# Attention values of two head groups gathered in one half bank, and the softmax shift rows moved by one DMA a half

**Profiler page.** One profiled execution on the slowest core, in us unless ns is written; L12 is line 12 of the kernel. 1 busy time (PEld: TensorE's weight loads), 2 busy tenths in 40 slices (PEclk: granted clock), 3 DMA queues, 4 the chain that ended last, 5 costly groups with the idle time before them and its releaser, 6 DMA issues.

```text
span 822.5 us, 20972 instructions
## 1 busy us (share of the span) xinstructions
PE 712.4 (87%) x5268; PEld 461.6 (56%) x5268; DVE 589.1 (72%) x2467; ACT 534.1 (65%) x1294; POOL 478.0 (58%) x784
## 2 busy tenths in 40 slices
PE   2578999999999999999999999999887699999790
PEld 1345565555555655555555555555554377777690
DVE  4367788778878887788878887888895354756651
ACT  2347777777777777777777777777766433544660
POOL 4236666666666666666666666666556587754033
PEclk9679999999999999999999999999999789999895
DMA  8222222222222222222222222222220298112020
GB/s 238 73 47 49 58 57 52 57 55 51 50 48 54 55 52 50 59 50 54 49 47 59 52 52 52 58 55 49 51 56 11 71 131 222 51 49 61 26 81 17
DMA packets 65455, 51.57 MB, mean 63 GB/s; under 512 B 12576, under 2 KB 60448, under 8 KB 65376
## 3 DMA queue, kind: packets, MB, share of 16 engines
q1 hardware_dynamic: 60384, 45.61, 24.6%
q10 hardware_dynamic: 1872, 3.80, 1.7%
q0 software_dynamic: 3120, 1.35, 0.9%
HBM read 11.24 MB, written 9.08 MB: 25 GB/s over the span
## 4 chain that ended last, share of the span: by engine, by line
PE 64%; DVE 9%; DMA 9%; issue 7%; ACT 5%; SPq 4%; POOL 1%; ACTq 0%; DVEq 0%; POOLq 0%
PE ps_s L1365 11%; PE ps_a L1350 8%; PE ps_s L1446 6%; DMA q_diag<-negT 6%; PE ps_o L1375 6%; PE ps_w L1297 5%; PE ps_w L1290 4%; PE ps_b L1392 4%; PE ps_w L1436 4%; PE ps_a L1436 3%; DVE ps_a L459 3%; PE ps_a L1349 2%; PE ps_o L1380 2%; DMA x_sb<-in_x 2%; PE ps_b L1429 2%
## 5 line engine op out<-in xcount | busy, mean ns | idle before, releaser
L459 DVE CUSTOM_DVE_ANT_0 ps_a<-ps_a,mask_sb 128x256 f32<-128x256 f32 x512 | 208.0, 448 | 106.7 <-PE ps_a L1350 94.8
L1087 ACT ACTIVATE probs<-ps_s 128x512 f32<-128x512 f32 x384 | 233.4, 609 | 77.2 <-PE ps_s L1365 75.5
L1365 PE MATMUL ps_s<-q_diag,kT 128*128 128x512 f32 x384 | 182.3, 476 | 24.3 <-DMA q_diag<-negT 16.5
L912 POOL TENSOR_SCALAR_AFFINE_SELECT probs<-probs 128x512 f32<-128x512 f32 x256 | 156.7, 636 | 67.1 <-ACT probs L1087 67.1
L1350 PE MATMUL ps_a<-k_diag,qT 128*128 128x512 f32 x384 | 184.7, 482 | 4.1 <-DVE neg_max L459 3.2
L922 POOL TENSOR_SCALAR_AFFINE_SELECT probs<-probs 128x512 f32<-128x512 f32 x128 | 85.8, 670 | 92.0 <-ACT probs L1087 90.6
L1365 PEld LDWEIGHTS ps_s<-q_diag,kT 128*128 128x128 f32 x384 | 73.0, 190 | 57.9 <-issue 46.7
L451 DVE TENSOR_REDUCE neg_max<-ps_a 128x4 f32<-128x512 f32 x128 | 87.2, 682 | 5.7 <-PE ps_a L1350 5.5
L1350 PEld LDWEIGHTS ps_a<-k_diag,qT 128*128 128x128 f32 x384 | 76.0, 198 | 20.6 <-DVE neg_max L459 18.5
L1375 PE MATMUL ps_o<-probs,v_aug 128*32 128x256 f32 x1024 | 82.2, 393 | 0.0
L1290 PE MATMUL ps_w<-w_sb,xnT 128*128 128x384 f32 x128 | 62.5, 575 | 15.0 <-ACT xnT L1036 7.5
(11 more groups left out here) (140 smaller groups left out, 1273.0 us busy)
## 6 DMA issues: line engine op xcount, KB each, us to landing
k_diag<-kT SPq DMA_DIRECT2D x256, 64.0 KB, 2.0
q_diag<-qT SPq DMA_DIRECT2D x256, 48.0 KB
x_dram<-x_sb SPq DMA_DIRECT2D x1, 4096.0 KB, 31.5
out_x<-fin SPq DMA_DIRECT2D x16, 256.0 KB, 2.3
q_diag<-negT SPq DMA_DIRECT2D x128, 8.0 KB
w_sb<-in_w SPq DMA_DIRECT2D x8, 256.0 KB, 4.7
slot_tok<-tok_id,slot_i POOLq DMA_INDIRECT x64
probs<-in_masks SPq DMA_DIRECT2D x1, 512.0 KB, 3.5
```

Source lines behind the costliest of these rows:

```text
L459: last = v.tensor_tensor_reduce(i, i, mask_sb[:, 1, 0:T], -1.0, -NEG, ALU.add, ALU.min, neg_max[:, 1, h:h + 1])
L912: last = gp.affine_select(out=d, in_=d, compare_op=ALU.is_ge, fill=zero, base=1 - a, pattern=[[0, HG], [3 - 2 * a, P]], channel_multiplier ...
L1087: s.activation(o, i, ACT.Exp, scale=SM_SCALE).then_inc(exp_done, 1)
L1365: mm(ps_s[u % 2][:], keys, q).then_inc(s_done, 1)
```

**Timings so far.**

| | before |
|---|---|
| median of 3 runs | 820.99 us (820.57 to 822.3) |
| profiled execution | 824.31 us, span 822.5 us |
| TensorE matmul (PE) busy | 712.4 us, 87% |
| VectorE (DVE) busy | 589.1 us, 72% |
| ScalarE (ACT) busy | 534.1 us, 65% |
| GpSimd (POOL) busy | 478.0 us, 58% |

**Task.**

```python
# x: (32, 256, 128); attention with 16 heads of 8, window 128, causal, rotary on q and k
def attn(query):                      # query = layernorm(x)
    q = apply_rotary((query @ Wq.T).reshape(B, T, 16, 8))
    k = apply_rotary((query @ Wk.T).reshape(B, T, 16, 8))
    v = (query @ Wv.T).reshape(B, T, 16, 8)
    scores = einsum('bhqd,bhkd->bhqk', q, k) * 8 ** -0.5
    scores = where((j > i) | (j < i - 127), -inf, scores)
    out = einsum('bhqk,bhkd->bhqd', softmax(scores), v)
    return out.reshape(B, T, 128) @ Wo.T + bo
x = x + layernorm(attn(layernorm(x)))
# 8 experts of 160 tokens each; a token past its expert's 160 takes the dense layer
x = x + layernorm(moe_or_dense(layernorm(x)))
```

**Modification.** The copies, transposes and quotients of the values are regrouped, and the shift rows are moved otherwise:

- Head groups 0 and 1 accumulate in one half of the bank `ps_o`, groups 2 and 3 in the other. The values of odd groups sit 16 columns further in their 32-column slot, so the second group adds zeros to the first group's rows. ScalarE makes one copy of 128x512 a batch in place of four of 128x256.
- `o_T` makes four transposes in one slot (u = 5) in place of two times four (u = 3 and 5), and VectorE makes one reciprocal and one product a batch in place of two of each.
- The columns of Wv and the rows of Wo are permuted on the host to suit the new order of heads.
- `shift_rows` issues one DMA a half in place of two. `spread_q` moves 32 rows in place of 24 for three of its four DMAs.
- The transpose `neg_T(n, 1)` moves from slot 0 of step n to slot 11 of the step before, ahead of `values` there, and ScalarE's copy of it from slot 1 to slot 0.

```diff
--- before.py
+++ after.py
@@ -42,6 +42,8 @@
 HG = 4
 G = NH // HG
 SLOT = 32
+SUB = SLOT // 2
+VHALF = TT * NH // 2 * SLOT + SUB
 NE, CAP, HID = 8, 160, 512
 HC = HID // P
 N = B * T
@@ -168,18 +170,18 @@
         rope_c = sb("rope_c", [P, TT, 2 * NH, DH], held=phase1)
         rope_s = sb("rope_s", [P, TT, 2 * NH, DH], held=phase1)
         rope = sb("rope", [P, TT, 2 * NH, DH], held=phase1)
-        v_raw = sb("v_raw", [P, TT, NH, DH], held=phase1)
+        v_raw = sb("v_raw", [P, 2, TT, NH // 2 * DH], held=phase1)
         aug = sb("aug", [P, TT, 2 * NH, SLOT], F32R, held=phase1)
         ones_f = sb("ones_f", [P, 2 * TT * NH], held=phase1)
         qT = [sb(f"qT{i}", [P, G, T], F32R, held=phase1) for i in range(RING)]
         neg_parts = sb("neg_parts", [P, 2, TT, 2, NH // 2], F32R, held=phase1)
         negT = sb("negT", [NH, 2, T], F32R, held=phase1)
         neg_max = sb("neg_max", [P, TT, NH], held=phase1)
-        v_aug = [sb(f"v_aug{i}", [P, TT, NH, SLOT], held=phase1) for i in range(RING)]
+        v_aug = [sb(f"v_aug{i}", [P, 2 * VHALF], held=phase1) for i in range(RING)]
         probs = [sb(f"probs{i}", [P, HG, 3, P], held=phase1) for i in range(2)]
         mask_f = probs[1][:].rearrange("p h a n -> p (h a n)")[:, 0:8 * P].rearrange("p (a n) -> p a n", a=2)
-        oT = sb("oT", [P, G, T], held=phase1)
-        rden = sb("rden", [P, NH], held=phase1)
+        oT = sb("oT", [P, 2, T], held=phase1)
+        rden = sb("rden", [P, TT * NH], held=phase1)
         o_tok = sb("o_tok", [P, TT, NH, DH], held=phase1)
         o_tokT = sb("o_tokT", [P, T], held=phase1)
         at = sb("at", [P, TT, D], held=phase1)
@@ -362,7 +364,7 @@
                 settle(sp, sp_passed)
                 wait(sp, s_done, NU * (b - 1) + NU // 2 * (half + 1))
                 for c in range(HG):
-                    q = slice(32 * c, 32 * c + 24)
+                    q = slice(32 * c, 32 * c + (32 if c else 24))
                     sp.dma_start(q_diag[q, 2 * half:2 * half + 2, c, :].bitcast(F32),
                                  qT[i][q, 2 * half:2 * half + 2].bitcast(F32)).then_inc(q_spread[half], 16)
@@ -371,10 +373,8 @@
                 sp.wait_ge(negT_ready, 2 * b + half + 1)
                 settle(sp, sp_passed)
                 wait(sp, s_done, NU * (b - 1) + NU // 2 * (half + 1))
-                for a in range(2):
-                    sp.dma_start(q_diag[24 + a:25 + a, 2 * half:2 * half + 2, :, :].bitcast(F32),
-                                 negT[NH // 2 * a:NH // 2 * (a + 1), half, :].bitcast(F32))\
-                        .then_inc(shift_in[half], 16)
+                sp.dma_start(q_diag[24:26, 2 * half:2 * half + 2, :, :].bitcast(F32),
+                             negT[:, half, :].bitcast(F32)).then_inc(shift_in[half], 16)
 
             def step(n, par, has):
                 if has(n):
@@ -460,17 +460,16 @@
                                                   neg_max[:, 1, h:h + 1])
                 last.then_inc(max_done, 1)
 
-            def divide(b, t):
-
-                dve.wait_ge(otok_psum, 2 * b + t + 1)
-                st = Steps(dve, norm_step, 4 * b + 2 * t)
-                o = ps_b[:].rearrange("p (h s) -> p h s", s=SLOT)
-                if t == 0:
-                    wait(dve, otokT_done, b)
+            def divide(b):
+
+                dve.wait_ge(otok_psum, b + 1)
+                st = Steps(dve, norm_step, 2 * b)
+                o = ps_b[:].rearrange("p (h s) -> p h s", s=SUB)
+                wait(dve, otokT_done, b)
                 st.did(v.reciprocal(rden[:], o[:, :, DH]))
                 st.wait()
-                st.did(v.tensor_tensor(o_tok[:, t], o[:, :, 0:DH],
-                                       rden[:].unsqueeze(2).broadcast_to([P, NH, DH]), ALU.mult))
+                st.did(v.tensor_tensor(o_tok[:].rearrange("p t h d -> p (t h) d"), o[:, :, 0:DH],
+                                       rden[:].unsqueeze(2).broadcast_to([P, TT * NH, DH]), ALU.mult))
 
             def attn_out(b):
@@ -660,8 +659,6 @@
                     rotary(n + 3)
                 if has(n + 1):
                     row_max(n + 1, 5)
-                if has(n - 1):
-                    divide(n - 1, 0)
                 if has(n + 1):
                     row_max(n + 1, 6)
                 if mark:
@@ -678,8 +675,8 @@
                             route_mark(0, 3 + k)
                         if place:
                             route_slot(0, 4 + k)
-                    if has(n - 1) and k == 1:
-                        divide(n - 1, 1)
+                    if has(n - 1) and k == 0:
+                        divide(n - 1)
                 if parts:
                     norm_newton(n, has, st, parts, 0)
                 if has(n + 1):
@@ -853,6 +850,12 @@
         def _(pool):
             gp = nc.gpsimd
             zero = pool.to_reg(0.0)
+
+            def v_slots(i):
+
+                return v_aug[i][:].rearrange("p (a s) -> p a s", a=2)[:, :, 0:VHALF - SUB]\
+                    .rearrange("p a (h s) -> p a h s", s=SLOT)
+
             gp.memset(ones_f[:], 1.0).then_inc(pads_ready, 1)
             gp.memset(aug[:].bitcast(F32), 0.0).then_inc(pads_ready, 1)
             pool.wait_ge(pads_ready, 2)
@@ -864,7 +867,7 @@
                 gp.memset(v_aug[i][:], 0.0).then_inc(pads_ready, 1)
                 pool.wait_ge(pads_ready, 3 + i)
 
-                gp.memset(v_aug[i][:, :, :, DH:DH + 1], 1.0).then_inc(ones_ready, 1)
+                gp.memset(v_slots(i)[:, :, :, DH:DH + 1], 1.0).then_inc(ones_ready, 1)
 
             def sum_rope(b):
@@ -899,7 +902,9 @@
                 pool.wait_ge(vraw_ready, b + 1)
                 wait(pool, pv_done, G * (b - 2))
                 settle(pool, pool_passed)
-                gp.tensor_copy(v_aug[par][:, :, :, 0:DH], v_raw[:]).then_inc(vaug_ready, 1)
+                gp.tensor_copy(v_slots(par)[:, :, :, 0:DH],
+                               v_raw[:].rearrange("p a t (h d) -> p a (t h) d", d=DH))\
+                    .then_inc(vaug_ready, 1)
 
             def causal(b, g):
@@ -1038,7 +1043,8 @@
             def evict_v(b):
                 act.wait_ge(rope_parts, b + 1)
                 wait(act, vaug_ready, b)
-                s.copy(v_raw[:], ps_w[:, :, 2 * D:3 * D].rearrange("p t (h d) -> p t h d", d=DH))\
+                s.copy(v_raw[:].rearrange("p a t n -> p t a n"),
+                       ps_w[:, :, 2 * D:3 * D].rearrange("p t (a n) -> p t a n", a=2))\
                     .then_inc(vraw_ready, 1)
 
             def high_parts(b, part):
@@ -1070,7 +1076,7 @@
             def evict_neg(b, half):
 
                 act.wait_ge(neg_psum, 2 * b + half + 1)
-                wait(act, shift_in[half], 32 * b)
+                wait(act, shift_in[half], 16 * b)
                 s.copy(negT[:, half, :], ps_w[0:NH, half, 0:T]).then_inc(negT_ready, 1)
 
             def exps(b, u):
@@ -1086,9 +1092,9 @@
                     i = ps_s[u % 2][:].rearrange("p (h a q) -> p h a q", h=2, a=2)
                 s.activation(o, i, ACT.Exp, scale=SM_SCALE).then_inc(exp_done, 1)
 
-            def evict_oT(b, g):
-                act.wait_ge(pv_done, G * b + g + 1)
-                s.copy(oT[:, g, :], ps_o[:, 0:T]).then_inc(oT_ready, 1)
+            def evict_oT(b):
+                act.wait_ge(pv_done, G * b + G)
+                s.copy(oT[:].rearrange("p a n -> p (a n)"), ps_o[:]).then_inc(oT_ready, 1)
 
             def evict_otokT(b):
                 act.wait_ge(otokT_done, b + 1)
@@ -1127,18 +1133,14 @@
                 i2 = (par + 2) % RING
                 cs = norm_cols(n, has)
                 for u in range(NU):
-                    if has(n - 1) and u == 0:
-                        evict_oT(n - 1, 2)
-                    if has(n) and u == 1:
+                    if has(n) and u == 0:
                         evict_neg(n, 1)
                     if has(n - 4) and u == 1:
                         evict_xn2T(n - 4)
                     if has(n - 1) and u == 3:
-                        evict_oT(n - 1, 3)
+                        evict_oT(n - 1)
                     if has(n + 2) and u == 6:
                         evict_k(n + 2, i2, 0)
-                    if has(n) and u == 6:
-                        evict_oT(n, 0)
                     if has(n + 2) and u == 7:
                         evict_k(n + 2, i2, 1)
                     if has(n + 1) and u == 8:
@@ -1147,8 +1149,6 @@
                         evict_q(n + 2, i2, 0)
                     if has(n - 1) and u == 9:
                         evict_otokT(n - 1)
-                    if has(n) and u == 9:
-                        evict_oT(n, 1)
                     if has(n + 2) and u == 10:
                         evict_q(n + 2, i2, 1)
                     if has(n + 4) and u == 11:
@@ -1354,7 +1354,7 @@
                 g, k = divmod(u, 3)
                 if u in (0, 6):
                     pe.wait_ge(q_spread[u // 6], 16 * HG * (b + 1))
-                    pe.wait_ge(shift_in[u // 6], 32 * (b + 1))
```

(48 more changed lines are left out.)

**Outcome.** Change in run time: -4.5%.

The kernel with the change takes 786.6 us (median of 4 runs, 783.83 to 789.41), against 821.58 us before (4 runs, one more than in the table ahead, 820.57 to 822.3). The ratio is 0.9554 (95% interval 0.952 to 0.9587): 35 us faster.

What follows compares the result with a forecast made beforehand. TensorE was taken to set the pace in the attention phase. Savings of 0.60 + 0.26 + 0.59 + 0.1 less 0.4 gave 1.15 us a batch, 32 us over some 28 batches: 789 us, range 775 to 808.

Steps and rivals of the forecast that it cites:

- The DMA term: Ahead of a batch's first scores: shift rows land over 1 us earlier, so TensorE's 0.59 us wait goes.
- The moved transpose: Slot 11: wait for GpSimd charged 0.4 us a batch; slot 1's projection stops waiting for a copy, at least 0.26.
- The transposes' term: Four of eight value transposes leave TensorE, 0.60 us a batch; vanished copy and quotient waits give perhaps 0.1.
- The way to the other side: Slot 11: GpSimd wait grows past 1.5 us, delaying next batch's exponentials and masks; 828 us, chance of slower 0.07.

**Why the prediction was right in its time and wrong in its parts.**

The forecast was 789 us, from 1.15 us saved in each of 28 batches; measured were 786.6 us, and 1.15 us as the mean of 31 batches. The sum came out by luck: the mechanism of its largest saving, the queue of DMAs, was right, but hardly a term had the size that was measured, and the misses made up for each other.

**The main cause is the sync engine's DMA queue.** It works one DMA after the other, and ten of them (four for k, four for q, two for the shift rows) stand between the copy of the transposed keys of a coming batch and the first scores of the next one. They held the queue 7.8 us, the last of them landed 1.97 us after it was issued, and the scores came 9.2 us after the first; TensorE finished its work of that stretch earlier and waited. With the DMA edits alone (32 rows in place of 24 in three of four q DMAs, one shift DMA in place of two) the kernel went from 823.3 to 796.6 us, 26.7 of the 35 us; with only these undone in the changed kernel it took 804.7 us and TensorE waited for the shift rows again. The two edits shorten the queue about equally: the wider q DMAs alone gave 18.9 us, the single shift DMA alone 19.6 us.

Where the other terms went is seen in two stretches of a batch, from the scores of slot 11 to the first scores of the next batch (slot 0), and from there to the scores of slot 2. Means in us over 21 to 24 batches, from 100 to 500 us of one trace each:

| kernel | slot 11 to 0 | slot 0 to 2 | whole batch |
|---|---|---|---|
| before | 3.31 | 3.11 | 18.40 |
| DMA part alone | 2.31 | 3.23 | 17.59 |
| moved transpose alone | 3.33 | 2.52 | 17.88 |
| both of these | 2.90 | 2.67 | 17.70 |
| values' part alone | 3.44 | 3.11 | 18.28 |
| change without the moved transpose | 2.14 | 3.20 | 17.32 |
| change | 2.62 | 2.70 | 17.34 |
| change with its transposes twice | 2.60 | 2.69 | 17.78 |

**The DMA term was under-sized.** The forecast gave the early shift rows 0.59 us a batch, the wait written beside the one matmul. Alone the DMA part took 1.00 us off the stretch ahead of the first scores and 0.81 us off a batch. The row of one matmul's wait is too small a measure here: its weight load had stood 1.20 us in the same place. From the start of the projection ahead of them the scores came 1.50 us later in the kernel before and 0.46 us later with the DMA part alone, though the projection's record lasts 0.91 us in both, so part of the gap lay under that record.

**The moved transpose: the direction by itself was wrong, in the company of the others it was near nothing.** The forecast charged it 0.4 us a batch for its wait for GpSimd and gave it 0.26 for the wait for a copy that it removes from the projection of slot 1, a small net loss. The second figure was too small: slots 0 and 1 became 0.59 us shorter (3.11 to 2.52 us). Alone it gained 15.5 us (807.8 us), because its wait for GpSimd, 0.74 us, fell into the gap ahead of the late shift rows and cost nothing more (3.31 and 3.33 us). With the DMA part in, that gap is gone: it takes 0.59 us in slot 11 (2.31 to 2.90 us) and gives 0.56 in slots 0 and 1 (3.23 to 2.67). The kernel with both took 800.8 us against 796.6 with the DMA part alone, 4 us more, with intervals that just overlap. In the whole change it takes 0.48 us and gives 0.50; the kernel gained 35.0 us with it and 34.0 without, within the spread.

**The transposes' term was over-sized, and ScalarE was wrongly put at nothing.** The forecast took 0.60 us for four transposes and 0.1 for the waits of the values' copies and quotients, and said of ScalarE, with one copy in place of four, that it bounds nothing. Doubling the four transposes in the changed kernel cost 0.43 us in the chain, some 13 us in all, so they do cost TensorE's time. But the values' part alone gave 4.1 us, and 7.3 us on top of the DMA part: once the transposes of slot 3 are gone, TensorE reaches slot 5 before VectorE, which does the rotary products first, has read out the previous tile of the row maxima. That wait was absent from 100 to 500 us before; it is 9.4 us there with the values' part alone and 15.3 us in the change. In the kernel before, the wait for the shift rows took back another part, rising from 13.8 to 21.1 us.

On top of the DMAs and the moved transpose together the values' part gave 12.5 us. That is near the price of four transposes by chance: in the traces 0.28 of the 0.36 us a batch stand ahead of the first scores (2.90 to 2.62 us), where no transpose of the values was, and only 0.08 in the rest. There TensorE waits less for GpSimd (8.8 / 23 = 0.38 us in place of 16.1 / 22 = 0.73). In every kernel with the values' part GpSimd's parts of the row maxima ended 1.00 to 1.01 us after the scores of slot 11 began, in every kernel without it 1.33 to 1.34 us, and ScalarE's copy ahead of the first projection came at 1.06 in place of 1.32 us. The order of the engines' rows gives the reason: ScalarE's copy of the values in slot 9, 0.37 us, stood ahead of the exponentials whose mask GpSimd makes before it comes to those parts. The copy was not removed without the rest of the values' part, so this last step is argued from the order and the times.

**The way to the other side** was that the moved transpose holds up everything behind it, 828 us. The wait exists, 8.8 us from 100 to 500 us, and it ends as soon as GpSimd's two short operations do; there it never grew past 0.4 us in the change (0.8 us with the values as before), and over the whole run one reached 2.8 us.

The worths of the parts by themselves, 26.7, 15.5 and 4.1 us, add to 46 us where the change gives 35. Two of them, the DMA part and the moved transpose, close the same gap.

**What to carry to other kernels.**

Where a queue of DMAs lies between two stages, add up the time for which each DMA holds the queue and lay it beside what the compute engine does meanwhile; here 0.6 us off such a queue was worth 19 us, more than the 13 us that four transposes a batch cost. Measure a wait from start to start of the matmuls around it, and not by the idle time beside one of them. Price removed work at the place where it stands: ask which engine the busy one will wait for once it arrives earlier, as the row maxima behind the rotary products did here. An engine that is busy three quarters of the time can still hold the others up at one place, as ScalarE's copies did. A wait that two edits both close must be counted once, so measure them together before adding their gains, and an edit that gains alone (the moved transpose, 15.5 us) may be worth nothing once its neighbour is in.

**What the runs showed of the hardware.**

A DMA of 24 rows held the sync engine's queue longer than one of 32 rows that moves a third more: the median was 811 ns for the q DMAs before, and 597 ns when three of four had 32 rows and nothing else was changed, with the least at 778 and 590 ns; the k DMAs of 32 rows had 605 ns. The two shift DMAs took 674 ns each with 8 KB, and the one that replaces them 675 ns with 16 KB in the changed kernel. So the time on the queue went by the shape of the transfer and hardly by its size.

The Trainium skill, in "DMA: Bandwidth & Descriptors", section "Why a DMA increments its semaphore by 16 and not by 1", states that the number of DMA engines is the largest one up to 16 that divides the slowest dimension (of those longer than 1) on both sides, and that for DMAs of the hardware kind, as which the profile lists those of this queue, the issuing sequencer itself writes the part of the semaphore that is missing to 16. By that rule 32 rows use 16 engines and 24 rows use 12, with an extra write by the sequencer. The measured 0.2 us more for 24 rows agree in direction. The one shift DMA of the change writes two rows, so it uses two engines by the same rule, with the extra write too, and held the queue only 675 ns: the number of engines does not order the times by itself. No run here counts the engines of a transfer or times the extra write.
